# Top-2 routing computed from shifted logits, with one exponential call per block and both slot numbers in one product

## The edit

Per block, `take_logits` gets the choice of both experts: the best is where the shifted logit (logit minus row maximum) is 0, the second is the maximum after the best has been pushed down. The mask for `count` is written there. The second's shifted logit is stored beside the 16 others, so that one activation gives the exponentials of all 17. `choose` keeps only the weights: with the best exponential equal to 1, the first weight is 1 / (1 + second + 1e-9 total). The running count per expert starts from the expert's slot base, so positions come out as slot numbers; the products with both one-hot choices are one instruction over 128 values, followed by one reduction and one conversion. The scatter waits once for both places. The order of calls on each engine is kept.

```diff
@@ -1367,18 +1367,21 @@
     ln_d, ln_1, ln_e = (Norm(m, ctx, "t_ln_" + n, a) for n in "d1e")
     base = h_base
     tail = Carver(m.arena, m.free_at)
-    logits, shifted, prob, hit, rank, one1, one2 = (tail.take(TT, E_) for _ in range(7))
-    expd = left = shifted
-    pos, over, dest, pick_ = (a.take(TT, E_) for _ in range(4))
+    logits, left = tail.take(TT, E_), tail.take(TT, E_)
+    shifted_and_second = tail.take(TT, E_ + 1)
+    shifted, second = shifted_and_second[:, :, 0:E_], shifted_and_second[:, :, E_]
+    picks, chosen = tail.take(2, TT, E_), tail.take(2, TT, E_)
+    hit, rank = picks[:, 0], picks[:, 1]
+    pos, over, dest = (a.take(TT, E_) for _ in range(3))
     totals, running, earlier, keep = (a.take(E_, TT) for _ in range(4))
     taken_so_far = a.take(E_, 1)
-    top, total, inv, best1, best2, v1, v2 = (a.take(TT) for _ in range(7))
-    den, place = a.take(2, TT), a.take(2, TT)
+    top, total, den, best2 = (a.take(TT) for _ in range(4))
+    place = a.take(2, TT)
     token = tail.take(NT)
     mask = a.take(TT, E_, dt=BF16)
     lower, ones = a.take(P, dt=BF16), a.take(P, dt=BF16)
     lower_f, ones_f = silu[:, 0:P], silu[:, P:2 * P]
-    backward, slot_base = a.take(E_), a.take(E_)
+    backward, slot_end = a.take(E_), a.take(E_)
     raw = a.take(2, CT, 4)
     weight = a.take(2, CT)
     weight1, weight2 = a.take(CT), a.take(CT)
@@ -1826,7 +1829,7 @@
 
         def exponentials(b):
             act.wait_ge(maxed, b + 1)
-            act.activation(expd, shifted, ACT.Exp).then_inc(exped, 1)
+            act.activation(shifted_and_second, shifted_and_second, ACT.Exp).then_inc(exped, 1)
 
         def step(e, s):
             for n, (kind, i, half) in enumerate(PIECES_UP):
@@ -2013,12 +2016,6 @@
             dve.tensor_tensor(x_of(b), base, x_of(b), ALU.add).then_inc(x_out, 1)
             dve.wait_ge(x_out, b + 1)
 
-        def best_of(values, value, best, one):
-            then(dve.tensor_tensor(hit, values, wide(value), ALU.is_equal))
-            then(dve.tensor_tensor(rank, hit, rows(backward), ALU.mult))
-            then(dve.tensor_reduce(best, rank, AX.X, ALU.max))
-            then(dve.tensor_tensor(one, rows(backward), wide(best), ALU.is_equal))
-
         def take_logits(b):
             if b:
                 dve.wait_ge(exped, b)
@@ -2030,35 +2027,32 @@
             for c in range(2):
                 dve.wait_ge(out_taken[c], outs.through("logits", b))
             then(dve.tensor_reduce(top, logits, AX.X, ALU.max))
-            dve.tensor_tensor(shifted, logits, wide(top), ALU.subtract).then_inc(maxed, 1)
+            then(dve.tensor_tensor(shifted, logits, wide(top), ALU.subtract))
+            best1 = m.h_wide[:, b * TT:b * TT + TT, D + 1]
+            then(dve.scalar_tensor_tensor(rank, shifted, 0.0, rows(backward), ALU.is_equal, ALU.mult))
+            then(dve.tensor_reduce(best1, rank, AX.X, ALU.max))
+            then(dve.tensor_tensor(chosen[:, 0], rows(backward), wide(best1), ALU.is_equal))
+            then(dve.scalar_tensor_tensor(left, chosen[:, 0], -BIG, shifted, ALU.mult, ALU.add))
+            then(dve.tensor_reduce(second, left, AX.X, ALU.max))
+            then(dve.tensor_tensor(hit, left, wide(second), ALU.is_equal))
+            dve.sem_inc(maxed, 1)
+            then(dve.tensor_tensor(rank, hit, rows(backward), ALU.mult))
+            then(dve.tensor_reduce(best2, rank, AX.X, ALU.max))
+            then(dve.tensor_tensor(chosen[:, 1], rows(backward), wide(best2), ALU.is_equal))
+            dve.tensor_tensor(mask, chosen[:, 0], chosen[:, 1], ALU.add).then_inc(masked, 1)
 
         def choose(b):
             dve.wait_ge(exped, b + 1)
-            then(dve.tensor_reduce(total, expd, AX.X, ALU.add))
-            then(dve.reciprocal(inv, total))
-            then(dve.tensor_tensor(prob, expd, wide(inv), ALU.mult))
-            then(dve.tensor_reduce(v1, prob, AX.X, ALU.max))
-            best_of(prob, v1, best1, one1)
-            then(dve.scalar_tensor_tensor(left, one1, -2.0, prob, ALU.mult, ALU.add))
-            then(dve.tensor_reduce(v2, left, AX.X, ALU.max))
-            best_of(left, v2, best2, one2)
-            dve.tensor_tensor(mask, one1, one2, ALU.add).then_inc(masked, 1)
-            then(dve.tensor_tensor(den[:, 0], v1, v2, ALU.add))
-            then(dve.tensor_scalar(den[:, 0], den[:, 0], 1e-9, None, ALU.add))
-            then(dve.reciprocal(den[:, 1], den[:, 0]))
+            then(dve.tensor_reduce(total, shifted, AX.X, ALU.add))
+            then(dve.scalar_tensor_tensor(den, total, 1e-9, second, ALU.mult, ALU.add))
+            then(dve.tensor_scalar(den, den, 1.0, None, ALU.add))
             tags = m.h_wide[:, b * TT:b * TT + TT]
             if b == 0:
                 for c in range(BLOCKS - O_RAWS, BLOCKS):
                     wait_stored(m, dve, c)
                 then(dve.tensor_copy(m.h_wide[:, :, D], token))
-            dve.tensor_tensor(tags[:, :, D + 2], v1, den[:, 1], ALU.mult).then_inc(marked, 1)
-            dve.tensor_tensor(tags[:, :, D + 3], v2, den[:, 1], ALU.mult).then_inc(marked, 1)
-            dve.tensor_copy(tags[:, :, D + 1], best1).then_inc(marked, 1)
-
-        def place_choice(b, k, one):
-            then(dve.tensor_tensor(pick_, dest, one, ALU.mult))
-            then(dve.tensor_reduce(place[:, k], pick_, AX.X, ALU.add))
-            dve.tensor_copy(m.scatter_at[:, k, b * TT:b * TT + TT], place[:, k]).then_inc(placed, 1)
+            then(dve.reciprocal(tags[:, :, D + 2], den))
+            dve.tensor_tensor(tags[:, :, D + 3], second, tags[:, :, D + 2], ALU.mult).then_inc(marked, 1)
 
         def find_places(b):
             dve.wait_ge(out_made[1], outs.through("count", b))
@@ -2067,20 +2061,19 @@
             flat = [v.rearrange("p e t -> p (e t)") for v in (running, keep, totals)]
             then(dve.tensor_tensor_scan(*flat, 0.0, ALU.mult, ALU.add))
             then(dve.tensor_tensor(earlier, running, totals, ALU.subtract))
-            if b:
-                then(dve.tensor_tensor(earlier, earlier, taken_so_far.to_broadcast([P, E_, TT]), ALU.add))
-                then(dve.tensor_tensor(taken_so_far, taken_so_far, running[:, :, TT - 1:TT], ALU.add))
-            else:
-                then(dve.tensor_copy(taken_so_far, running[:, :, TT - 1:TT]))
+            then(dve.tensor_tensor(earlier, earlier, taken_so_far.to_broadcast([P, E_, TT]), ALU.add))
+            then(dve.tensor_tensor(taken_so_far, taken_so_far, running[:, :, TT - 1:TT], ALU.add))
             dve.wait_ge(out_made[0], outs.through("count", b))
             dve.tensor_tensor(pos, ps_out[:, 0, 0:TT * E_].rearrange("p (t e) -> p t e", e=E_), earlier.rearrange("p e t -> p t e"), ALU.add)\
                .then_inc(out_taken[0], 1)
             dve.wait_ge(out_taken[0], outs.through("count", b))
-            then(dve.tensor_scalar(over, pos, float(CAP), FAR, ALU.is_ge, ALU.mult))
-            then(dve.tensor_tensor(dest, pos, rows(slot_base), ALU.add))
-            then(dve.tensor_tensor(dest, dest, over, ALU.add))
-            place_choice(b, 0, one1)
-            place_choice(b, 1, one2)
+            then(dve.tensor_tensor(over, pos, rows(slot_end), ALU.is_ge))
+            then(dve.scalar_tensor_tensor(dest, over, FAR, pos, ALU.mult, ALU.add))
+            then(dve.tensor_tensor(picks.rearrange("p a t e -> p a (t e)"),
+                                   dest.rearrange("p (a t) e -> p a (t e)", a=1).to_broadcast([P, 2, TT * E_]),
+                                   chosen.rearrange("p a t e -> p a (t e)"), ALU.mult))
+            then(dve.tensor_reduce(place.rearrange("p a t -> p (a t)"), picks.rearrange("p a t e -> p (a t) e"), AX.X, ALU.add))
+            dve.tensor_copy(m.scatter_at[:, :, b * TT:b * TT + TT], place).then_inc(placed, 1)
 
         def take(e, s, first, end):
             for i in range(first, end):
@@ -2157,6 +2150,8 @@
             dve.wait_ge(constants_in, 80)
             then(dve.tensor_copy(lower, lower_f))
             then(dve.tensor_copy(ones, ones_f))
+            then(dve.tensor_copy(taken_so_far.rearrange("p e a -> p (e a)"), slot_end))
+            then(dve.tensor_scalar(slot_end, slot_end, float(CAP), None, ALU.add))
             other_weights()
 
         mix(0)
@@ -2252,10 +2247,10 @@
         def scatter(b):
             if b == 0:
                 pool.wait_ge(m.zeroed, 16 * CLEARINGS)
-            pool.wait_ge(marked, 3 * b + 3)
+            pool.wait_ge(marked, b + 1)
+            pool.wait_ge(placed, b + 1)
             pool.wait_ge(erow, b + 1)
             for k in range(2):
-                pool.wait_ge(placed, 2 * b + k + 1)
                 for t in range(b * TT, b * TT + TT):
                     pool.indirect_dma_start(
                         out=m.slots_in[:, :], out_offset=bass.IndirectOffsetOnAxis(ap=m.scatter_at[:, k, t:t + 1], axis=0),
```

(2 more changed lines are left out.)

## The computation

```python
def _mlp(h, wg, wu, wd):
    return jax.nn.silu(h @ wg) * (h @ wu) @ wd
...
C = int(np.ceil(CAP_FACTOR * NK / E))                # 640
logits = x_tokens @ router_w + router_b
probs = jax.nn.softmax(logits, axis=-1)
vals, idx = jax.lax.top_k(probs, K)                  # K = 2
vals = vals / (jnp.sum(vals, axis=-1, keepdims=True) + 1e-09)
idx_flat = idx.reshape(NK)
vals_flat = vals.reshape(NK)
oh_e = jax.nn.one_hot(idx_flat, E, dtype=x.dtype)
pos = (jnp.cumsum(oh_e, axis=0) * oh_e).sum(axis=1) - 1
within = (pos < C).astype(x.dtype)
pos_c = jnp.clip(pos, 0, C - 1).astype(jnp.int32)
x_pair = x_tokens[token_ids] * within[:, None]
expert_inputs = jnp.zeros((E, C, d), x.dtype).at[idx_flat, pos_c].add(x_pair)
expert_outputs = jax.vmap(_mlp)(expert_inputs, w_gate, w_up, w_down)
gathered = expert_outputs[idx_flat, pos_c] * (vals_flat * within)[:, None]
output_tokens = gathered.reshape(N, K, d).sum(axis=1)
return x + _mlp(x, sw_gate, sw_up, sw_down) + output_tokens.reshape(b, s, d)
```

## Where the time went without the edit

| what | value |
| --- | --- |
| time, median of 3 runs | 2085.54 us |
| time of the profiled execution | 2089.36 us |
| its span | 2087.6 us |
| TensorE matmul busy | 1922.7 us, 92% |
| VectorE busy | 1705.8 us, 82%, 2498 instructions |
| ScalarE busy | 1430.8 us, 69% |
| GpSimd busy | 1020.7 us, 49% |
| mean granted TensorE clock | 0.983 of full speed |

### Profiler output for the unedited kernel

One profiled execution on the slowest core, in us unless ns is written; L12 is line 12 of the kernel. 1 busy time (PEld: TensorE's weight loads), 2 busy tenths in 40 slices (PEclk: granted clock), 3 DMA queues, 4 the chain that ended last, 5 costly groups with the idle time before them and its releaser, 6 DMA issues. The chain is left out here.

```text
span 2087.6 us, 30169 instructions
## 1 busy us (share of the span) xinstructions
PE 1922.7 (92%) x10235; PEld 801.0 (38%) x10235; DVE 1705.8 (82%) x2498; ACT 1430.8 (69%) x1962; POOL 1020.7 (49%) x875
## 2 busy tenths in 40 slices
PE   7889999989999989999899999889999978999997
PEld 4442221222222222222222211456666545777775
DVE  6769999999999999999999999757898874443443
ACT  5669999999999999999999999545544531112111
POOL 4764654445444344544454444344674562433434
PEclk9999999999999999999999999999999988999999
DMA  6653221225312043312022010210100114544541
GB/s 214 199 179 62 54 58 33 52 46 114 56 41 52 22 101 66 69 42 51 22 74 78 29 39 32 56 40 21 51 31 11 51 34 142 123 110 100 125 108 25
DMA packets 117917, 146.82 MB, mean 70 GB/s; under 512 B 26233, under 2 KB 97746, under 8 KB 117072
## 3 DMA queue, kind: packets, MB, share of 16 engines
q1 hardware_dynamic: 103184, 130.97, 23.2%
q0 software_dynamic: 14592, 14.08, 3.8%
HBM read 105.24 MB, written 55.08 MB: 77 GB/s over the span
## 5 line engine op out<-in xcount | busy, mean ns | idle before, releaser
L2511 DVE SCALAR_TENSOR_TENSOR arena<-ps,arena 128x1024 f32<-128x1024 f32 (+1 forms) x1072 | 1138.7, 1130 | 40.5 <-ACT arena L2488 32.0
L2488 ACT ACTIVATE arena<-ps 128x1024 f32<-128x1024 f32 (+1 forms) x1207 | 1039.1, 929 | 86.1 <-PE ps L2436 75.5
L2436 PE MATMUL ps<-arena 128*128 128x512 bf16 (+3 forms) x2304 | 605.1, 366 | 83.9 <-DVE arena L2511 66.7
L2452 PE MATMUL ps<-arena,values 128*32 128x512 f32 (+3 forms) x4608 | 565.7, 568 | 2.9 <-ACT arena L2477 2.5
L2530 POOL TENSOR_SCALAR arena<-arena 128x512 f32<-128x512 f32 x135 | 259.5, 1922 | 427.7 <-ACT arena L2493 427.7
L2436 PEld LDWEIGHTS ps<-arena 128*128 128x128 bf16 x2304 | 154.2, 97 | 703.9 <-DVE arena L2511 533.3
L2272 POOL DMA_INDIRECT out<-values,slot_ids x80 | 124.1, 1552 | 213.3 <-DVE values L2138 187.1
L1836 ACT ACTIVATE arena<-ps 128x320 f32<-128x320 f32 x64 | 28.0, 438 | 227.5 <-PE ps L1658 227.5
L2452 PEld LDWEIGHTS ps<-arena,values 128*32 128x32 f32 x4608 | 94.1, 108 | 231.4 <-issue 184.9
L2533 POOL TENSOR_TENSOR arena<-arena 128x512 f32<-128x512 f32 x135 | 172.8, 1280 | 11.2
L2550 POOL TENSOR_SCALAR_AFFINE_SELECT arena<-arena 128x512 f32<-128x512 f32 (+2 forms) x142 | 80.4, 592 | 164.0 <-DVE arena L2511 163.9
(11 more groups left out here) (212 smaller groups left out, 1881.2 us busy)
## 6 DMA issues: line engine op xcount, KB each, us to landing
arena<-parts_dram SPq DMA_DIRECT2D x320, 64.0 KB, 2.3
parts_dram<-arena SPq DMA_DIRECT2D x32, 384.0 KB, 3.0
arena<-parts_dram SPq DMA_DIRECT2D x24, 512.0 KB, 7.6
arena<-in_gate_and_up SPq DMA_DIRECT2D x16, 704.0 KB, 4.2
slots_in_dram<-in_empty_slots SPq DMA_DIRECT2D x20, 520.0 KB, 4.2
arena<-slots_in_dram SPq DMA_DIRECT2D x16, 650.0 KB, 4.9
arena<-inverses_dram SPq DMA_DIRECT2D x32, 256.0 KB
attn_dram<-arena SPq DMA_DIRECT2D x32, 256.0 KB, 2.2
```

Of the source, the lines that this page charges most:

```text
L2436: last = pe.matmul(ps_s[:, unit.bank + i, p.at:p.at + p.width], m.k_stack[:, group.g % 2 * HG + p.head, p.kt * P:p.kt * P + P], q_stack[:, ...
L2452: last = pe.matmul(ps_o[32 * p.head:32 * p.head + 32, p.w0:p.w0 + p.width], m.values_flat[:, at:at + 32], probs[:, job.at % PROB_BANKS, p. ...
L2488: act.activation(probs[:, unit.slot:unit.slot + n], ps_s[:, unit.bank:unit.bank + n], ACT.Exp, scale=1.0 / DH ** 0.5).then_inc(exped, 1)
L2511: dve.scalar_tensor_tensor(p, ps_s[:, unit.bank:unit.bank + n], 0.0, p, ALU.not_equal, ALU.mult).then_inc(bank, 1)
```

## Expected

TensorE was taken as the limit, with 48.38 us of matmuls in a 50 us window. Terms 0.8 + 0.9 - 0.5 gave about 1.2 us less; with the clock, likeliest gain 2 us: 2083.5 us, range 2079.5 to 2087.0.

## On the chip

Run time went up by 0.67%.

The changed kernel takes 2101.96 us (median of 4 runs, 2098.48 to 2104.21) against 2086.18 us (median of 4, 2085.16 to 2089.19). The ratio is 1.0067 with a 95% interval of 1.0051 to 1.0083, so it is clear of 1; the two medians by themselves are 15.8 us apart, 0.76%. The spans of the two profiled executions differ by 14.9 us.

The account below looks back on a forecast made before the run.

Parts of the forecast that it names:

- How much VectorE work the change takes away: Per block take_logits gains 2.6 us, choose loses 3.5, find_places about 0.9: 1.8 us less, 14 us over eight blocks.
- In the steady part, changes of VectorE's work do not reach the end; only the last two blocks count: Token stage: TensorE limits, so VectorE's savings become its idle time; the end moves only where TensorE waits for VectorE.
- TensorE's wait for the mask of block 6 shrinks by 0.8 us only: Ahead of count(6), a 6.32 us wait: the mask comes earlier, but turning block 7 needs ScalarE's normalised rows; 0.8 us less.
- The wait ahead of up(7,1) shrinks by 0.9 us: Block 7: up(7,1) waited 2.94 us for hide(7,0), which stood behind find_places(7); 0.9 us less.
- The longer take_logits(7) costs 0.5 us: Ten more instructions ahead of hide(6,2) fall into GpSimd's wide work; 0.5 us charged after using up hide(6,2)'s slack.
- The slower case: GpSimd holds up each of take_logits(7)'s ten, down(6) starts some 3 us later, clock falls: 2089 us; slower had chance 0.13.
- The clock: It was 0.50 just after the 6.32 us wait; a shorter wait may keep it up, giving back 1 to 3 us.

## Review

### Why the prediction was wrong

The forecast was 2083.5 us within 2079.5 to 2087.0, most likely no difference; the measured time is 2101.96 us. The main cause of the outcome: the ten operations that the choice of the experts added to take_logits now run where GpSimd does its 1024-element operations, and those with two inputs in the on-chip memory, 0.23 us each otherwise, lasted up to 2.8 us, until GpSimd's operation ended. In all, 12 routing operations were held up for 20.8 us, against 5 for 8.6 us before. TensorE then stood still for the call behind them, most of all 4.69 us in block 5's take_logits and 4.22 us in block 7's. With those GpSimd operations replaced in both kernels by at least as long ones that do not hold VectorE up, the changed kernel took 2090.05 us and the kernel before 2094.04 us; with them in place, ten such operations added to take_logits of the kernel before cost 21 us by themselves.

Point by point:

- **How much VectorE work the change takes away.** Forecast 14 us over eight blocks. Without the excess of operations that were held up it is 14.0 us. Right. With the excess only 1.8 us are left of it.
- **In the steady part, changes of VectorE's work do not reach the end; only the last two blocks count.** This was read from 48.38 us of matmuls in a window of 50 us, and it is the step that failed. That share says that TensorE seldom waits, not how much further VectorE may slip before it does. TensorE was already 14.6 us behind the kernel before when the last matmuls of block 5, down(5), began, and only 0.8 us more were added by down(7). The step from 5.1 us at down(3) to 12.3 us at down(4) came with the one wait of 4.69 us behind block 5's take_logits and the low clock that followed it. That the margin is thin was also seen with ten operations put into choose of the kernel before: 17.5 us slower, with 4 routing operations held up for 5.5 us.
- **TensorE's wait for the mask of block 6 shrinks by 0.8 us only**, as the normalised rows bind next. It went from 6.32 to 5.47 us and ended with ScalarE's normalisation. Right.
- **The wait ahead of up(7,1) shrinks by 0.9 us.** It went from 2.94 to 2.26 us, 0.7 us. Right.
- **The longer take_logits(7) costs 0.5 us.** It was mis-sized: TensorE's wait for hide(6,2), the call behind it, went from 0.85 to 4.22 us, 3.4 us. The forecast had seen the subtraction take 2.75 us beside GpSimd's wide work and said that the ten would fall into the same work, and yet the charge covers next to none of that. Two of them took 2.78 and 2.03 us. The slower case that it named, three us lost there and an end at 2089 us, had this mechanism, but in one block.
- **The clock.** A clock kept up by shorter waits was to give back 1 to 3 us. It did not: the granted clock was 0.86 between 1700 and 1750 us (0.80 before), but 0.83 between 1650 and 1700 us (0.97 before), where the 4.69 us wait lies. Behind that wait four matmuls took 3.73 us at a granted clock of 0.50, against 1.96 us at 1.00 in the kernel before.

Of the 5.1 us by which TensorE was behind at down(3), 1.1 us were there when the token stage began and 2.6 us came before the first logits, in code that the change barely touches. The kernel before lost the latter as well in one of its variants, with GpSimd's wide operations cut, and the changed kernel did not lose them in another, with the ten operations behind hide(b,2). That they are no part of the effect was shown for the 2.6 us only, from one trace of each kernel, so the shares of the first 5 us stay rough. Also open is how the 17.5 us of the ten in choose add up.

### What to carry to other kernels

Counting a change's instructions at their free length holds only if they stay where they were: before moving small VectorE operations, look at what GpSimd runs at the new place. A chain of dependent operations with two inputs in the on-chip memory paid here the rest of each wide GpSimd operation that it met, so move it to where GpSimd issues DMAs or works on few elements, or give the wide work to another place. And a busy TensorE is no proof of slack on the engine that feeds it: test it by adding work at the very place.

### What the runs showed of the hardware

- One GpSimd operation of 2.0 us held up one 0.23 us operation of VectorE at a time, and the next dependent one then met the next GpSimd operation: 2.78 and 2.03 us in a row, 1.94, 2.05 and 1.56 us in another block.
- What counts is the kind of operation, not how busy GpSimd is. Beside power operations on 4 elements (2.17 us for two) VectorE's operations with two inputs took 0.22 to 0.23 us, and beside the issue of indirect DMAs (0.97 us each) mostly 0.22 to 0.29 us. The exceptions began beside the last issue ahead of a wide operation and lasted until that one ended, 2.78 us at most. Whether the power operations leave VectorE alone for what they compute or for their 4 elements was not separated.
- A reduction with one input ran in 0.22 us even inside a wide operation. A conversion with one input, usually 0.17 us, took 1.74 us there.
- The same ten operations cost 21 us in one place and nothing measurable there once the wide operations were cut, though they took 19.4 us of VectorE in all.
